# Depthwise product in plain fp32 on four 64x64 tiles of the array, both slots of a region in one group

### What does this kernel compute?

```python
def conv(x, w, stride, pad, groups=1): ...        # NCHW, fp32
def bn(x, s, b): return x * s[None, :, None, None] + b[None, :, None, None]

def region_layer_dw(x, wdw, sdw, bdw, wpw, spw, bpw):      # G = 7: 7 x 7 regions, own weights each
    xr = ...                                               # B, G*G*C, h, w   (C = 12, h = w = 16)
    y = gelu(bn(conv(xr, wdw, 1, 1, groups=G * G * C), sdw, bdw))   # depthwise 3x3
    y = bn(conv(y, wpw, 1, 0, groups=G * G), spw, bpw)              # pointwise
    xr = y + xr
    ...

x = gelu(bn(conv(x, w0, 1, 1), s0, b0))            # x: 32 x 3 x 112 x 112
x = region_layer_dw(x, wdw, sdw, bdw, wpw, spw, bpw)
x = gelu(x)
x = gelu(bn(conv(x, w1, 4, 0), s1, b1))
x = gelu(bn(conv(x, w2, 2, 0), s2, b2))
x = bn(conv(x, w3, 2, 0), s3, b3)
h = tokens of x, class token in front
h = h + long_convolution(layernorm(h)); h = h + attention_and_experts(layernorm(h))
```

### What was edited?

The 120 rows of a slot are put into two groups of 60 (six channels each) that begin at partitions 0 and 64. The depthwise product, block diagonal by channel, becomes two 60x48 products for each slot and row offset, in plain fp32 from A itself; the two slots of a region are taken together, and the four products of one row offset go to the four quadrants of the array (rows 0 or 64, columns 0 or 64; the second slot's groups are swapped). Ah, Al, the second GELU of conv0 and VectorE's subtraction for Al go. Pointwise keeps its three fp32r products, with matrices of 112x128 (a swapped one for odd slots); conv1's weights get a gap. A region's weights come by six smaller transfers in place of one. conv0 runs one slot further ahead, conv1 stands ahead of pointwise, and TensorE's loop over rows of regions is unrolled.

```diff
 def load_region(gy, it):
     r = it * G + gy
     sp.dma_start(xin[:, gy], xtiles[bass.ds(r, 1)]....).then_inc(s_x[gy], 16)
-    sp.dma_start(wr[:, gy], wreg[bass.ds(r, 1)].rearrange("o p n -> (o p) n")).then_inc(s_w[gy], 16)
+    w = wreg[bass.ds(r, 1)].rearrange("o p n -> (o p) n")
+    for g in range(2):
+        i = slice(g * GI, (g + 1) * GI)
+        sp.dma_start(wr[g * CG:g * CG + GI, gy], w[i]).then_inc(s_w[gy], 16)
+        sp.dma_start(wr[g * CG + GI:g * CG + GA, gy], w[MI:MA].rearrange("(s g c) n -> g s c n", s=2, g=2)[g]).then_inc(s_w[gy], 16)
+        sp.dma_start(ws[(1 - g) * CG:(1 - g) * CG + GI, gy], w[i, 3 * MI:]).then_inc(s_w[gy], 16)

 def depthwise(k, it):                      # TensorE
-    if k % 2 == 0:
-        pe.wait_ge(s_ws, it * G + k // 2 + 1)
-    pe.wait_ge(s_A, t + 1)
+    pe.wait_ge(s_ws, it * G + k // 2 + 1)
+    pe.wait_ge(s_A, t + 2)
     if k >= 2:
-        pe.wait_ge(s_B, t - 1)
-    o = ps[0:MI, 2 + k % 2, 0:N]
-    for w in (wh, wl):
-        for dy in range(3):
-            mm(o, w[:, gy, dy * MI:(dy + 1) * MI], Ah[:, k % 2, dy:dy + RS, :],
-               start=(w is wh and dy == 0), stop=False)
-    pe.wait_ge(s_Al, t + 1)
+        pe.wait_ge(s_B, t)
     for dy in range(3):
-        last = mm(o, wh[:, gy, dy * MI:(dy + 1) * MI], Al[:, k % 2, dy:dy + RS, :], start=False, stop=(dy == 2))
-    last.then_inc(s_dw, 1)
+        for m, g in ((0, 0), (0, 1), (1, 0), (1, 1)):
+            c = (g if m == 0 else 1 - g) * CG
+            last = mm(ps[c:c + GI, 2 + m, 0:N], wr[g * CG:g * CG + GA, gy, dy * MI + g * GI:dy * MI + (g + 1) * GI],
+                      A[g * CG:g * CG + GA, (k + m) % G, dy:dy + RS, :], start=(dy == 0), stop=(dy == 2))
+            if dy == 2 and g == 1:
+                last.then_inc(s_dw, 1)

-def slot(k, it, more=4):                   # TensorE
-    if more > 3:
-        conv0(k + 3, it)
-    if more > 2:
-        depthwise(k + 2, it)
+def slot(k, it, more=5):
+    if more > 4:
+        conv0(k + 4, it)
+    if k % 2:
+        conv1(k, it)
     if more > 1:
         pointwise(k + 1, it)
-    if k % 2:
-        conv1(k, it)
+    if k % 2 == 0 and more > 2:
+        depthwise(k + 2, it)
...
-with pe.Fori(0, G - 1) as it:
+for it in range(G - 1):

 def gelu_conv0(k, it):                     # ScalarE
-    for o in (Ah[:, k % 2, 1:1 + RS, :], A[:, k % G]):
-        last = fn(o, ps[0:MA, k % 2, 0:N].rearrange("p (b r) -> p r b", b=B), ACT.Gelu, ...)
-    last.then_inc(s_A, 1)
+    fn(A[:, k % G, 1:1 + RS, :], ps[0:MR, k % 2, 0:N].rearrange("p (b r) -> p r b", b=B), ACT.Gelu, ...).then_inc(s_A, 1)

-def slot(k, it, more=4):                   # ScalarE
+def slot(k, it, more=5):
     if k % 2 == 0 and k >= 2:
         gelu_conv1(k // 2 - 1, it)
     if k == NT + 1:
         gelu_conv2(it)
-    if more > 3:
-        gelu_conv0(k + 3, it)
+    if more > 4:
+        gelu_conv0(k + 4, it)
     gelu_region(k, it)
     if more > 2:
         gelu_dw(k + 2, it)

-def split_conv0(k, it):                    # VectorE
-    dve.wait_ge(s_A, it * NT + k + 1)
-    ve.tensor_tensor(Al[:, k % 2, 1:1 + RS, :], A[:, k % G], Ah[:, k % 2, 1:1 + RS, :].bitcast(F32),
-                     ALU.subtract).then_inc(s_Al, 1)

-def slot(k, it, more=5):                   # VectorE
+def slot(k, it, more=6):
     if more > 1:
         split_dw(k + 1, it)
-    if more > 4:
-        split_input(k + 4, it)
-    if more > 3:
-        split_conv0(k + 3, it)
+    if more > 5:
+        split_input(k + 5, it)
     if more > 1:
         add_input(k + 1, it)
```

More of the change, by code:

```diff
@@ L39 @@
 LEAD = 3
+CG, GI, GA = 64, MI // 2, MA // 2
+MR, MO = 128, CG + GI
 TS = 256
@@ L115, in tower @@
             xh, xl = early("xh", [KX, NXH, 2, N], F32R), early("xl", [KX, 2, N], F32R)
[L116 to L124, removed]
+            w0h, w0l = early("w0h", [KX, MR], F32R), early("w0l", [KX, MR], F32R)
+            v0 = early("v0", [MR, 4])
+            wr = early("wr", [MR, G, WR])
+            ws = early("ws", [MO, G, MI + 4])
+            wh, wl = early("wh", [MO, G, 2, CG], F32R), early("wl", [MO, G, 2, CG], F32R)
+            wsh, wsl = early("wsh", [MO, G, 2, CG], F32R), early("wsl", [MO, G, 2, CG], F32R)
+            A = early("A", [MR, G, RS + 2, B])
+            Bt = early("Bt", [MO, 2, N])
+            Bh, Bl = early("Bh", [MO, 2, N], F32R), early("Bl", [MO, 2, N], F32R)
+            Ct = early("Ct", [MO, 2, N])
+            Dt = early("Dt", [MO, 3, 2, RS, B])
+            w1p = early("w1p", [MO, 4 * 96])
             Et = early("Et", [96, G, 2, B, 4])
@@ L238, in tower @@
         s_init = sem("s_init")
+        s_v0, s_gap, s_pz = sem("s_v0"), sem("s_gap"), sem("s_pz")
         s_conv0, s_dw, s_pw, s_conv1, s_conv2, s_conv3 = (sem(n) for n in
@@ L308, in _ @@
             load_region(0, 0)
+            for g in range(2):
+                o, n = g * CG, PK["v"][0]
+                sp.dma_start(v0[o:o + GI, :], pack[g * GI:(g + 1) * GI, n:n + 4]).then_inc(s_v0, 16)
+                sp.dma_start(v0[o + GI:o + GA, :], pack[MI:MA, n:n + 4].rearrange("(s g c) n -> g s c n", s=2, g=2)[g]).then_inc(s_v0, 16)
+                sp.dma_start(v0[o + GA:o + CG, :], pack[0:CG - GA, n:n + 4]).then_inc(s_v0, 16)
+                sp.dma_start(w1p[o:o + GI, :], pack[g * GI:(g + 1) * GI, PK["w1"][0]:PK["w1"][0] + 4 * 96]).then_inc(s_gap, 16)
+            sp.dma_start(w1p[GI:CG, :], pack[MI:MI + CG - GI, PK["w1"][0]:PK["w1"][0] + 4 * 96]).then_inc(s_gap, 16)
+            sp.dma_start(wr[GA:CG], wreg[0:G, MI:MI + CG - GA].rearrange("g p n -> p g n")).then_inc(s_gap, 16)
+            sp.dma_start(ws[GI:CG], wreg[0:G, MI:MI + CG - GI, 3 * MI:].rearrange("g p n -> p g n")).then_inc(s_gap, 16)
             sp.dma_start(qk[:, :], qpack).then_inc(s_const, 16)
@@ L318, in _ @@
             sp.dma_start(kd.rearrange("(h c) l -> c h l", h=2), kp[:, :, :]).then_inc(s_kd, 16)
-            sp.wait_ge(s_init, 2)
+            sp.wait_ge(s_init, 1)
             for p in range(2):
@@ L449, in conv0 @@
                     pe.wait_ge(s_A, t - 1)
-                o = ps[0:MA, k % 2, 0:N]
+                o = ps[0:MR, k % 2, 0:N]
                 hi = xh[:, DBUF[gy], k % 2, :]
@@ L479, in pointwise @@
                     pe.wait_ge(s_C, t)
-                o = ps[0:MI, 4, 0:N]
-                mm(o, wh[0:MI, gy, 3 * MI:4 * MI], Bh[:, k % 2, :], start=True, stop=False)
-                mm(o, wl[0:MI, gy, 3 * MI:4 * MI], Bh[:, k % 2, :], start=False, stop=False)
+                o = ps[:, 4, 0:N]
+                hi, lo = ((wsh, wsl) if k % 2 else (wh, wl))
+                hi, lo = (w[:, gy].rearrange("p g n -> p (g n)") for w in (hi, lo))
+                mm(o, hi, Bh[:, k % 2, :], start=True, stop=False)
+                mm(o, lo, Bh[:, k % 2, :], start=False, stop=False)
                 pe.wait_ge(s_Bl, t + 1)
-                mm(o, wh[0:MI, gy, 3 * MI:4 * MI], Bl[:, k % 2, :], start=False, stop=True).then_inc(s_pw, 1)
+                mm(o, hi, Bl[:, k % 2, :], start=False, stop=True).then_inc(s_pw, 1)
             def conv1(k, it):
@@ L494, in conv1 @@
                 for dy in range(4):
-                    last = mm(ps[0:96, 5 + gy % 2, 0:256], pkc("w1", MI, dy * 96, dy * 96 + 96),
+                    last = mm(ps[0:96, 5 + gy % 2, 0:256], w1p[:, dy * 96:dy * 96 + 96],
                               Dt[:, DBUF[gy], :, dy:RS:4, :], start=(dy == 0), stop=(dy == 3))
@@ L516, in conv3 @@
                 last.then_inc(s_conv3, 1)
-            pe.wait_ge(s_init, 1)
-            pe.wait_ge(s_w0s, 2)
+            pe.wait_ge(s_w0s, 4)
             conv0(0, 0)
@@ L524, in _ @@
             conv0(1, 0)
-            depthwise(0, 0)
             pe.wait_ge(s_fact, 1)
@@ L528, in _ @@
             conv0(2, 0)
+            pe.wait_ge(s_gap, 16 * 5)
+            pe.wait_ge(s_pz, 1)
+            depthwise(0, 0)
+            conv0(3, 0)
             pe.wait_ge(s_fact, 2)
@@ L533, in _ @@
             last.then_inc(s_fpe, 1)
-            depthwise(1, 0)
             pointwise(0, 0)
-            def slot(k, it, more=4):
-                if more > 3:
-                    conv0(k + 3, it)
-                if more > 2:
-                    depthwise(k + 2, it)
+            def slot(k, it, more=5):
[3 more added lines that the diff above has]
+                    conv1(k, it)
                 if more > 1:
                     pointwise(k + 1, it)
-                if k % 2:
-                    conv1(k, it)
+                if k % 2 == 0 and more > 2:
+                    depthwise(k + 2, it)
                 if k == NT:
@@ L768, in gelu_conv0 @@
             def gelu_conv0(k, it):
-                half = k % 2
-                act.wait_ge(s_conv0, it * NT + k + 1)
-                for o in (Ah[:, k % 2, 1:1 + RS, :], A[:, k % G]):
-                    last = fn(o, ps[0:MA, k % 2, 0:N].rearrange("p (b r) -> p r b", b=B), ACT.Gelu,
-                              scale=pkc("v", MA, 2 * half, 2 * half + 1), bias=pkc("v", MA, 2 * half + 1, 2 * half + 2))
```

(68 more changed lines are left out.)

### What does the profiler show before the change?

The page is one execution under the profiler, slowest core; times in us unless marked ns, Lnnn a source line. Parts: engine busy times, 40 slices in busy tenths (PEclk is TensorE's granted clock), DMA queues, the critical chain, the costliest instruction groups (busy, mean ns, idle before and its releaser), DMA issues.

```text
span 978.7 us, 15609 instructions
## 1 busy us (share of the span) xinstructions
PE 833.9 (85%) x4866; PEld 663.6 (68%) x4866; DVE 623.5 (64%) x1363; ACT 579.3 (59%) x1007; POOL 478.9 (49%) x551
## 2 busy tenths in 40 slices
PE   3998999999999999999719569999896149999990
PEld 1675676776776767767419457888775149999990
DVE  3764696686876787766242576888754336666661
ACT  3986788888888888888430023444332047767660
POOL 3845777486665485513040122355434435666651
PEclk9898999999999999999855568999977569999996
DMA  9695689889999698624500740112201067888835
GB/s 239 204 321 114 152 259 290 244 230 289 253 295 272 200 271 245 195 70 102 119 12 1 284 184 12 36 25 34 28 17 37 8 190 190 208 204 209 227 68 166
DMA packets 79674, 159.11 MB, mean 163 GB/s; under 512 B 27594, under 2 KB 57287, under 8 KB 73503
## 3 DMA queue, kind: packets, MB, share of 16 engines
q0 software_dynamic: 29024, 77.72, 31.6%
q1 hardware_dynamic: 50595, 80.70, 27.0%
HBM read 124.80 MB, written 35.48 MB: 164 GB/s over the span
## 4 chain that ended last, share of the span: by engine, by line
PE 60%; issue 9%; DMA 9%; POOL 7%; DVE 6%; ACT 5%; SPq 3%; POOLq 0%; another core or an unknown queue 0%; ACTq 0%; DVEq 0%
PE ps L467 12%; PE ps L495 8%; PE ps L471 6%; DMA od<-yo,xs 4%; PE ps L633 4%; POOL od L1169 3%; PE ps L572 3%; PE ps L605 3%; POOL xs L1161 3%; PE ps L600 2%; PE ps L585 2%; PE ps L452 2%; PE ps L484 2%; PE ps L453 2%; PE ps L454 2%
## 5 line engine op out<-in xcount | busy, mean ns | idle before, releaser
L1237 DVE TENSOR_TENSOR Al<-A,Ah 120x512 fp32r<-120x512 f32 x98 | 85.4, 871 | 68.0 <-ACT A L773 65.8
L1248 DVE SCALAR_TENSOR_TENSOR Ct<-ps,wr,A 96x512 f32<-96x512 f32 x98 | 73.0, 745 | 39.6 <-PE ps L484 39.2
L773 ACT ACTIVATE Ah<-ps,pk 120x512 fp32r<-120x512 f32 x98 | 76.4, 780 | 35.3 <-PE ps L454 29.7
L495 PE MATMUL ps<-Dt,pk 96*96 96x256 f32 x392 | 93.1, 380 | 1.7 <-ACT Dt L788 1.6
L1231 DVE TENSOR_TENSOR xl<-xin,xh 108x512 fp32r<-108x512 f32 x98 | 82.1, 839 | 19.3 <-DMA xh<-in_xh 19.3
L1169 POOL DMA_INDIRECT od<-yo,xs x40 | 63.9, 1597 | 57.3 <-DVE yo L1578 50.0
L1242 DVE TENSOR_TENSOR Bl<-Bt,Bh 96x512 fp32r<-96x512 f32 x98 | 83.5, 852 | 3.0
L467 PE MATMUL ps<-Ah,wh 120*96 120x512 f32 x294 | 85.4, 399 | 0.0
L467 PE MATMUL ps<-Ah,wl 120*96 120x512 f32 x294 | 85.3, 399 | 0.0
L471 PE MATMUL ps<-Al,wh 120*96 120x512 f32 x294 | 84.9, 397 | 0.0
L495 PEld LDWEIGHTS ps<-Dt,pk 96*96 96x96 f32 x392 | 63.1, 162 | 25.6 <-ACT Dt L788 4.8
(11 more groups left out here) (234 smaller groups left out, 2172.2 us busy)
## 6 DMA issues: line engine op xcount, KB each, us to landing
w1r<-w1d SPq DMA_DIRECT2D x20, 1155.0 KB
xin<-in_xh SPq DMA_DIRECT2D x49, 432.0 KB
xh<-in_xh POOLq DMA_DIRECT2D x49, 432.0 KB, 6.4
w1d<-w1o POOLq DMA_DIRECT2D x8, 1155.0 KB, 5.6
w2d<-w2o POOLq DMA_DIRECT2D x8, 1152.0 KB, 6.9
w2r<-w2d SPq DMA_DIRECT2D x8, 1152.0 KB, 15.1
wr<-in_wreg SPq DMA_DIRECT2D x49, 181.9 KB, 6.4
w1f<-in_ew POOLq DMA_DIRECT2D x8, 768.0 KB, 5.6
```

Source lines behind the costliest of these rows:

```text
L495: last = mm(ps[0:96, 5 + gy % 2, 0:256], pkc("w1", MI, dy * 96, dy * 96 + 96), Dt[:, DBUF[gy], :, dy:RS:4, :], start=(dy == 0), stop=(dy = ...
L773: last = fn(o, ps[0:MA, k % 2, 0:N].rearrange("p (b r) -> p r b", b=B), ACT.Gelu, scale=pkc("v", MA, 2 * half, 2 * half + 1), bias=pkc("v" ...
L1237: ve.tensor_tensor(Al[:, k % 2, 1:1 + RS, :], A[:, k % G], Ah[:, k % 2, 1:1 + RS, :].bitcast(F32), ALU.subtract).then_inc(s_Al, 1)
L1248: ve.scalar_tensor_tensor(Ct[:, k % 2, :].rearrange("p (r b) -> p r b", b=B), ps[0:MI, 4, 0:N].rearrange("p (r b) -> p r b", b=B), wr[0:MI ...
```

### How fast was the old version?

| | before |
|---|---|
| median of three runs | 976.21 us |
| the profiled execution, its time | 980.23 us |
| its span in the profile | 978.7 us |
| PE busy, whole span | 833.9 us (85%) |
| PE busy, 120 to 240 us of the span | 119.47 us of 120.00 |
| ACT busy, 120 to 240 us | 100.91 us |
| DVE busy, 120 to 240 us | 88.57 us |
| POOL busy, 120 to 240 us | 79.94 us |
| share of the DMA engines' time, 120 to 240 us | 0.91 |
| granted clock of TensorE, 120 to 240 us | 1.00 |

### What did the forecast say?

The prediction took TensorE as the convolution stage's limit, then a serial loop with ScalarE: 7.4 + 2.3 + 0.3 = 10.0 us per region, 1.4 us more, by 49 regions +69 us, so 1045 us, range 1005 to 1105.

### What happened to the run time?

Run time went up by 11.1%.

The changed kernel takes 1087.85 us (median of four runs, 1079.51 to 1097.02), beside 976.24 us of the kernel before: a ratio of 1.1105, 95% interval 1.1002 to 1.1208. The medians are 112 us apart. The profiled execution took 1083.21 us, its span is 1081.6 us.

What follows compares the result with a forecast made beforehand.

Steps and rivals of the forecast that it cites:

- TensorE was the limit before: Convolution stage: TensorE sets the pace, 8.6 us per region of two slots, with no idle time between first matmuls.
- The depthwise product costs 2.8 us for twelve fp32 matmuls, four at a time: Depthwise product on TensorE: twelve 512-column matmuls, 0.92 us each, 11 us in a row, about 2.8 us four at once.
- The forecast's price for two at a time: Depthwise product, if only two tiles run at once: period about 11.5 us, time 1115 us; no separate chance given.
- The serial loop: conv1 waits for Dt, 3.0 us after the depthwise end; conv0 fills 0.7, TensorE idles 2.3, second pointwise waits 0.3 us.
- the forecast's terms: TensorE's work per region: 8.6 us, less 4.1 us of single-pass depthwise matmuls, plus about 2.8 us of fp32 ones.
- The way to the other side: First slot's GELUs start well before the depthwise group ends: period 7.4 us, time 917 us; chance of faster 0.12.

### Why the prediction came true, and where it was short

The changed kernel became 11% slower (1087.85 us for 976.24) because the new order of work makes TensorE and ScalarE wait for each other in turn once in each of the 49 regions; the proof is one run: with nothing but ScalarE's GELU of the region moved ahead of the depthwise GELUs, the kernel took 988.73 us, and TensorE's idle time ahead of conv1 fell from 94.6 to 1.6 us. An undisturbed region, below, is one in which none of the waits and slow stretches of only some regions falls.

**TensorE was the limit before.** This step held: it was busy in 431 of 438 us of the stage. So less work on it should have helped, and where nothing else stood in the way it did: with the region's GELU early, undisturbed regions took 7.98 us, for 8.6 us before.

**The depthwise product costs 2.8 us for twelve fp32 matmuls, four at a time.** This held: the group took 2.79 us, for 4.1 us of single-pass matmuls before. That two row halves of the array overlap as well as two column halves was open when the forecast was made; the changed kernel shows it, for twelve in a row would have taken about 11 us (an estimate, four passes at the pitch of 0.23 us) and two at a time half of it. The forecast's price for two at a time, 11.5 us a region and 1115 us, was added up too low: 5.5 in place of 2.8 us in the forecast's own period of 10.0 gives 12.7 us and about 1180 us.

**The serial loop.** The forecast was a Dt ready 3.0 us after the depthwise group, 2.3 us of idle time ahead of conv1, 0.3 us ahead of the second pointwise product, and a period of 10.0 us. Measured: conv1 started 2.88 us after the first matmul behind the group, with 1.92 us idle, then 0.24 us ahead of the second pointwise product, and a period of 10.14 to 10.15 us. By 49 regions the 1.5 us more than before are about 75 us. In part the period came out by luck. From the end of the depthwise group to conv1 it took 2.88 us where 3.0 were forecast, as ScalarE's GELUs follow each other at 0.66 to 0.68 us while one lasts 0.77; and from the start of conv1 to the end of the next group 7.27 us where 7.0 were. TensorE's own work had been put too low: the forecast's terms give 7.3 us (it wrote 7.4), and 7.98 us with 0.24 us of idle time in them were measured once the region's GELU was early.

**What the forecast left out: another 33 us by the means of the runs, 37 by the medians.** The predicted 1045 us (976 us and 49 times 1.4 us) took every region's loss as that of an undisturbed one. What it lacked has two main parts. TensorE's gaps let the granted clock fall: it was 0.95 in the stage for 0.99 before, and where it was at 1.2 GHz conv1 took 3.52 us for 1.97. Of the 49 conv1, 17 were slow. Filling the gaps with matmuls whose results nobody reads made the kernel 20 us faster, at a clock of 0.98 and with no slow conv1. And the loop had taken VectorE's low-part subtraction into it, which stretches to 2 or 3 us where it meets a long GpSimd subtraction: with these cut away the changed kernel took 16 us less (9 of them in the stage, by the profiled executions), while the kernel before, where VectorE had slack, did not change (977.30 for 977.48 us). The Trainium skill states the meeting of the two engines in "SBUF — State Buffer", section "Who interferes with whom": a VectorE instruction with two SBUF inputs contends with a GpSimd instruction that reads SBUF. The trace agrees: in one case VectorE's instruction started at 229.34 us, GpSimd's ended at 230.90, and VectorE's ended at 231.44, 0.54 us later, 2.10 us long where 0.69 is the median.

The two parts, the clock and the subtraction, were measured apart, each against runs that scatter by some us, so that they add up to 36 us, about what was missing, is no more than agreement. The profiled executions, one of each kernel, put the stage 114 us above the one before: 75 us are the loop, 15 went with the gaps filled and 9 with the subtractions cut. Of the 15 that are left, 7 lie ahead of the first conv1 (it began 33.5 us behind the first conv0, before 26.3); the rest stays open.

**The way to the other side.** The forecast named as its strongest rival that the GELUs of the first slot begin well before the group ends, so that nothing waits. They do not: ScalarE's first GELU began 0.10 us after the next conv0 had begun. In the kernel's order the four products of one row offset stand together, so the first slot is complete only with the last row offset, as the second is.

**The six small weight transfers** were not in the sum and cost nothing that shows in an undisturbed region: with the region's GELU early they are the same, and the period is TensorE's own work but for 0.24 us. What keeps that kernel from being faster still (TensorE idled 24.1 us ahead of conv0, for VectorE's low part of the input, which in turn waited 20.8 us for the input's transfers) was not tested by itself; with GpSimd's subtractions cut as well, 19.0 of the 24.1 us stayed.

### What carries over to other kernels?

When several steps are fused into one group on the limiting engine, look at what its result releases on the other engines, and in which order they take it: an operation that is ready long before (here the region's GELU) must stand ahead of the group's own, or the limiting engine waits for it behind work that it does not need yet. The undisturbed period was forecast from durations and program order to 2% here, in part by errors that cancelled; the disturbances that slack had hidden came on top as soon as the engines waited for each other, nearly half as much again. The new group is 1.3 us shorter per region, but that alone has not made the program faster: even with its consumer's order changed too it took 988.73 us, level with the kernel before (978.41 us). Only with GpSimd's long subtractions cut away as well, which leaves out the low parts of the expert weights, did it come out 1.4% under it.

### What did the runs show of the hardware?

- Four plain fp32 products of 60x48 in the four quadrants of the array run together: twelve of 512 columns took 2.79 us, where twelve in a row would take about 11 us (an estimate: four passes each, at the pitch of 0.23 us for a pass). The Trainium skill, "TensorEngine Tiling (Array Packing)", section "Key Properties", says that different tiles can run their weight loads and matmuls in parallel; the trace agrees, for fp32 products.
- Going over from the whole array to tiles cost little: the group began 0.40 to 0.43 us after the third pointwise product (182.27 to 182.70 us of the span), where in the kernel before plain fp32 products on the whole array began 0.23 us after the product ahead of them: 0.2 us in a region. The same section says that a change of the tiling mode drains TensorE; the trace agrees with a wait of that size going in. For the way back no price is shown: the second conv0 product came 0.34 us after the first (185.43 to 185.77), but behind conv1, which is plain fp32 on the whole array, the second product came 0.42 us after the first too (189.93 to 190.35).
- TensorE's granted clock fell to 1.2 GHz in stretches of a stage in which, behind the start, it never idled over 2.4 us at a time but was busy in 79% only; over the stage it was 0.95. With the idle gaps filled (92% busy) it was 0.98.
- More matmuls made the kernel faster: 14 useless ones per region, 20 us less.
- A two-input subtraction on VectorE (512 columns, 0.69 us) took up to 3.3 us where it met a long one on GpSimd; with GpSimd's cut in the changed kernel, no more than 1.0.
